# The walls of block 0 multiplied in attention's last slot, its y and the constants loaded there; the turns of q and of k wait for their own parts

### Which function is being tuned?

```python
x = x + tanh(g_xattn[0]) * layer(layernorm(x), pos, ...)   # 2 x 1024 tokens, 2048 features (H = 512, C = 4)
x = x + tanh(g_ffn[0]) * (layernorm(x) @ sign) * softplus(scale)

def layer_forward(hidden_states, ...):
    qkv_in = rat_read(hidden_states, attn_read_w, attn_read_g, attn_read_b, 3)
    attn_out = attention(qkv_in, qkv_w, position_ids)       # 16 heads of 32, causal
    hidden_states = rat_write(hidden_states, attn_out, attn_wod_w, attn_wab_w, attn_wab_b, attn_du_w, attn_du_b)
    ...                                                     # rat_read, gated MLP with M = 2048, rat_write

def rat_write(res, y, wod_w, wab_w, wab_b, du_w, du_b):
    o_d = y @ wod_w.T                                       # the "walls": 520 rows of wod_w
    A_B = y @ wab_w.T + wab_b                               # and 112 of wab_w, 632 in all
    delta = softplus(o_d[..., H:] @ du_w.T + du_b)
    ...                                                     # A_bar, B_bar from delta and A_B
    return (hs * A_full + out * B_full).reshape(b, l, H * C)
```

### What does the change do?

The low part of q waits for q's high part alone. Turning q waits for q's two parts, turning k (first at j = 2) for k's. The constants of the block phase are loaded at attention's start, the split walls stored in slot 1, block 0's y loaded at slot 12 and split by GpSimd at its last pair, into space of turned operands that are no longer read. In the last slot, at steps 1, 3, 5, 7 and 9, TensorE multiplies one group of 12 wall matmuls each, and VectorE copies it out a step later. The block phase begins block 0 with the expansions; its loads of hidden pieces come ahead of y 1 and of the walls. The semaphores of block 0's walls are incremented at the phase's start.

```diff
...
@@ attention_phase
+        YH, YL = (nc.alloc_sbuf_tensor_at(f"y_first_{n}", [P, HC, T], F32R, offset=st_at + (6 * k + 2) * 4 * L) for k, n in enumerate(("high", "low")))
+        YIN = ARAW[:, :, 0:T]
+        WALL_AT = {1: 0, 3: 1, 5: 2, 7: 3, 9: 4}
+        WALL_BANK = (*TURN, *MX, TURN[0])
+        consts = [(t[n][:], io[n]) for n in ("expand", "read2", "read2_gb", "bias", "du_b")]
...
@@ attention_phase, sync
                 load_operands(1)
+                for dst, src in consts:
+                    eng.dma_start(dst, src).then_inc(const_y_in.sem, const_y_in.unit)
                 for n in range(PAIRS + 1):
...
+                    if n == PAIRS - 4:
+                        for a in range(2):
+                            eng.wait_ge(stored[a].sem, stored[a].at(PAIRS // 4 - 1, 2))
+                        eng.wait_ge(wall_y_cut.sem, wall_y_cut.at(k=2))
+                        eng.dma_start(YIN, io["y_v"][:, 0:HC, 0:T]).then_inc(const_y_in.sem, const_y_in.unit)
...
+                        if n == 1:
+                            eng.wait_ge(wall_y_cut.sem, wall_y_cut.at(k=2))
+                            eng.dma_start(io["wall_s"], ASPLIT[:].bitcast(F32)).then_inc(wall_out.sem, wall_out.unit)
...
                 store_heads(PAIRS - 1)
-                eng.wait_ge(wall_cut.sem, wall_cut.at(k=2))
-                eng.dma_start(io["wall_s"], ASPLIT[:].bitcast(F32)).then_inc(wall_out.sem, wall_out.unit)
                 eng.wait_ge(wall_out.sem, wall_out.at())
+                eng.wait_ge(const_y_in.sem, const_y_in.at(k=len(consts) + 1))
...
@@ attention_phase, gpsimd
                 for n in range(PAIRS):
                     take_v(n)
+                    if n == PAIRS - 1:
+                        eng.wait_ge(const_y_in.sem, const_y_in.at(k=len(consts) + 1))
+                        eng.wait_ge(sc.sem, sc.at(n - 2, 2 * NSC))
+                        eng.tensor_tensor(YH[:], YIN, ONE[:].unsqueeze(2).to_broadcast([P, HC, T]), ALU.mult).then_inc(wall_y_cut.sem, wall_y_cut.unit)
+                        eng.wait_ge(wall_y_cut.sem, wall_y_cut.at(k=3))
+                        eng.tensor_tensor(YL[:], YIN, YH[:].bitcast(F32), ALU.subtract).then_inc(wall_y_cut.sem, wall_y_cut.unit)
                     for e in range(2):
                         probe(n, e)
                         cut_weights(n, e)
...
@@ attention_phase, tensor
                 def turn(n, j):
                     e, which, half = j // 4, j // 2 % 2, j % 2
+                    if j in (0, 2):
+                        eng.wait_ge(high.sem, high.at(n, j + 2))
+                        eng.wait_ge(low.sem, low.at(n, j // 2 + 1))
                     if j == 0:
-                        eng.wait_ge(high.sem, high.at(n, 4))
-                        eng.wait_ge(low.sem, low.at(n, 2))
...
+                def wall_sum(g):
+                    eng.wait_ge(wall_y_cut.sem, wall_y_cut.at(k=4))
+                    for e in (row_dve, row_act):
+                        eng.wait_ge(e.sem, e.at(PAIRS - 1, 2))
+                    eng.wait_ge(mx_read.sem, mx_read.at(PAIRS - 1, NMX))
+                    if g == HC:
+                        eng.wait_ge(wall_read_other.sem, wall_read_other.at(k=1))
+                    rows = slice(g * P, (g + 1) * P) if g < HC else slice(H, WALL)
+                    out = ps[0:P if g < HC else ROWS, WALL_BANK[g], 0:T]
+                    step = 0
+                    for ic in range(HC):
+                        for k, y in ((0, YH), (0, YL), (1, YH)):
+                            mm = eng.matmul(out, ASPLIT[:, ic, k, rows], y[:, ic], start=step == 0, stop=step == 3 * HC - 1,
+                                            skip_group_check=True)
+                            step += 1
+                    mm.then_inc(wall_summed.sem, wall_summed.unit)
...
+                        if n == PAIRS and p in WALL_AT:
+                            wall_sum(WALL_AT[p])
...
@@ attention_phase, vector
                 def take_low(n, o):
-                    eng.wait_ge(high.sem, high.at(n, 4))
+                    eng.wait_ge(high.sem, high.at(n, 2 * o + 2))
...
+                def wall_out(g):
+                    eng.wait_ge(wall_summed.sem, wall_summed.at(k=g + 1))
+                    if g < HC:
+                        ins = eng.tensor_copy(t["out_1"][:, g], ps[:, WALL_BANK[g], 0:T])
+                    else:
+                        eng.wait_ge(const_y_in.sem, const_y_in.at(k=len(consts) + 1))
+                        ins = eng.tensor_scalar(t["small_first"][:], ps[0:ROWS, WALL_BANK[g], 0:T], t["bias"][:, 0:1], None, ALU.add)
+                    ins.then_inc(wall_read_other.sem, wall_read_other.unit)
...
+                        if n == PAIRS and p - 1 in WALL_AT:
+                            wall_out(WALL_AT[p - 1])
...
@@ block_phase, sync
-                for dst, src in consts:
-                    eng.dma_start(dst, src).then_inc(const.sem, const.unit)
...
@@ block_phase, gpsimd
-                    load_y(0)
-                    load_walls(0)
-                    load_y(1)
                     for c in range(3):
                         load_h(0, c)
+                    load_y(1)
+                    load_walls(0)
                     store_h(0, 0)
...
@@ block_phase, tensor
-                eng.wait_ge(const.sem, const.at(k=len(consts)))
+
+                eng.sem_inc(proj.sem, proj.unit)
...
                 def first_write(v):
-                    if v != 1:
+                    if v > 1:
                         yield from walls(v)
                     yield from first_factors(v)
                     if v == 0:
                         yield from walls(1)
...
@@ block_phase, scalar
-                eng.wait_ge(const.sem, const.at(k=len(consts)))
+                for e in (yh, small_0, o_0):
+                    eng.sem_inc(e.sem, e.unit)
...
@@ block_phase, vector
-                eng.wait_ge(const.sem, const.at(k=len(consts)))
+                eng.sem_inc(yl.sem, yl.unit)
...
```

More of the change, by code:

```diff
@@ L725, in attention_phase @@
         S = [sb(f"stack_{n}", [P, KT, 2, STACK], F32R) for n in "qk"]
+        st_at = (nc.sbuf_base + 31) // 32 * 32
         ST = [[[sb(f"turned_{n}{a}{e}", [STACK + 1, L], F32R) for e in range(2)] for a in range(3)] for n in "qk"]
@@ L771, in attention_phase @@
         probed, judged = ev("probed", per=4), ev("judged", per=2)
-        weight_cut, wall_cut = ev("weight_cut", per=4), ev("wall_cut", per=2)
-        other, summed = ev("other", per=6), ev("summed")
+        weight_cut, wall_y_cut = ev("weight_cut", per=4), ev("wall_y_cut", per=4)
+        const_y_in = ev("const_y_in", unit=16)
+        wall_summed, wall_read_other = ev("wall_summed", per=HC + 2), ev("wall_read_other", per=HC + 5)
         def past(eng, count, i, k=1):
@@ L886, in _ @@
                         eng.wait_ge(wall_in.sem, wall_in.at())
-                        eng.tensor_tensor(ASPLIT[:, :, 0], ARAW[:], ONE[:].unsqueeze(2).to_broadcast([P, HC, WALL]), ALU.mult).then_inc(wall_cut.sem, wall_cut.unit)
-                        eng.wait_ge(wall_cut.sem, wall_cut.at(k=1))
-                        eng.tensor_tensor(ASPLIT[:, :, 1], ARAW[:], ASPLIT[:, :, 0].bitcast(F32), ALU.subtract).then_inc(wall_cut.sem, wall_cut.unit)
+                        eng.tensor_tensor(ASPLIT[:, :, 0], ARAW[:], ONE[:].unsqueeze(2).to_broadcast([P, HC, WALL]), ALU.mult).then_inc(wall_y_cut.sem, wall_y_cut.unit)
+                        eng.wait_ge(wall_y_cut.sem, wall_y_cut.at(k=1))
+                        eng.tensor_tensor(ASPLIT[:, :, 1], ARAW[:], ASPLIT[:, :, 0].bitcast(F32), ALU.subtract).then_inc(wall_y_cut.sem, wall_y_cut.unit)
             @block.tensor
@@ L991, in _ @@
                 weigh(PAIRS - 1, NSC - 1)
-                eng.wait_ge(other.sem, other.at(k=2))
-                eng.matmul(ps[:, 0, 0:1], t["ones_h"][:], OTHER[:, 0:1], start=True, stop=True).then_inc(summed.sem, summed.unit)
+                eng.wait_ge(wall_read_other.sem, wall_read_other.at(k=HC + 3))
+                eng.matmul(ps[:, 0, 0:1], t["ones_h"][:], OTHER[:, 0:1], start=True, stop=True).then_inc(wall_summed.sem, wall_summed.unit)
             @block.scalar
@@ L1124, in _ @@
                             head_out(n - 1, 0, (p - 8) // 2)
+                        if n == PAIRS and p - 1 in WALL_AT:
+                            wall_out(WALL_AT[p - 1])
                 for e in range(2):
                     head_out(PAIRS - 1, 1, e)
-                steps = 0
+                steps = HC + 1
                 def step(ins):
@@ L1132, in step @@
                     steps += 1
-                    ins.then_inc(other.sem, other.unit)
-                    eng.wait_ge(other.sem, other.at(k=steps))
+                    ins.then_inc(wall_read_other.sem, wall_read_other.unit)
+                    eng.wait_ge(wall_read_other.sem, wall_read_other.at(k=steps))
                 eng.wait_ge(judged.sem, judged.at(PAIRS - 1, 2))
@@ L1138, in _ @@
```

(48 more changed lines are left out.)

### Where does the old version spend its time?

How to read it: one execution, slowest core, us unless ns; L and a number is a source line. 1 busy time by engine, 2 the same in 40 slices (tenths; PEclk the granted TensorE clock), 3 DMA queues, 4 the chain that set the end, 5 groups by cost and what they waited for, 6 DMA issues and landing times.

```text
span 2337.3 us, 25217 instructions
## 1 busy us (share of the span) xinstructions
PE 2051.7 (88%) x9650; PEld 1399.8 (60%) x9650; DVE 1409.1 (60%) x1548; ACT 979.1 (42%) x1372; POOL 409.9 (18%) x322
## 2 busy tenths in 40 slices
PE   2689995999999995449999999999999999999998
PEld 0244554555555553226866777777777777766786
DVE  3567767677767650874944845946738747658300
ACT  3556651677777772325235243026133143340200
POOL 0000005555555540000000000110001110011111
PEclk8799996999999996779999999999999999999999
DMA  8748435665666645133745765975747765568665
GB/s 203 160 104 189 106 75 201 225 223 205 215 219 210 224 177 199 54 130 129 270 163 225 264 228 155 260 227 192 281 173 221 236 229 203 225 210 261 157 177 144
DMA packets 180458, 452.92 MB, mean 194 GB/s; under 512 B 64118, under 2 KB 64374, under 8 KB 164974
## 3 DMA queue, kind: packets, MB, share of 16 engines
q1 hardware_dynamic: 145854, 311.67, 40.4%
q0 software_dynamic: 32752, 129.41, 19.4%
q10 hardware_dynamic: 1728, 10.18, 1.2%
HBM read 304.04 MB, written 147.16 MB: 193 GB/s over the span
## 4 chain that ended last, share of the span: by engine, by line
PE 49%; DVE 5%; DMA 4%; ACT 2%; issue 1%; POOL 0%; SPq 0%; POOLq 0%; DVEq 0%; ACTq 0%
PE ps L1697 18%; PE ps L1510 8%; PE ps L1511 8%; PE ps L1512 8%; PE ps L1529 3%; DMA sign_h<-sign_h_scratch 2%; DMA up<-up_s_scratch 1%; PE ps L1568 1%; PE ps L1577 1%; DVE Y L2000 1%; PE ps L1618 1%; ACT L1726 1%; PE ps L1606 1%; DMA wall_a<-wall_s_scratch 1%; ACT E_mlp L1749 0%
## 5 line engine op out<-in xcount | busy, mean ns | idle before, releaser
L1697 PE MATMUL ps<-XH,sign_h 128*128 128x512 f32 x768 | 313.0, 408 | 7.5 <-DMA sign_h<-sign_h_scratch 7.4
L1697 PE MATMUL ps<-XL,sign_h 128*128 128x512 f32 x768 | 300.4, 391 | 0.0
L1084 DVE TENSOR_REDUCE maxes<-ps 128x1 f32<-128x512 f32 (+3 forms) x384 | 208.2, 554 | 118.6 <-PE ps L924 86.6
L1510 PE MATMUL ps<-ZH,up 128*128 128x512 f32 x512 | 219.2, 428 | 14.0 <-DVE ZL L2025 9.0
L1511 PE MATMUL ps<-ZL,up 128*128 128x512 f32 x512 | 202.3, 395 | 0.0
L1512 PE MATMUL ps<-ZH,up 128*128 128x512 f32 x512 | 202.2, 395 | 0.0
L1017 ACT ACTIVATE probs<-ps 128x512 f32<-128x512 f32 (+3 forms) x384 | 167.4, 485 | 42.4 <-PE ps L949 28.0
L1697 PEld LDWEIGHTS ps<-XH,sign_h 128*128 128x128 f32 x768 | 144.7, 188 | 55.1 <-issue 14.8
L965 PE MATMUL ps<-probs,v_ones 128*64 128x512 f32 (+3 forms) x768 | 174.5, 534 | 0.0
L921 PE MATMUL ps<-turned_k,turned_q 96*128 96x512 f32 (+3 forms) x384 | 160.0, 430 | 12.0 <-DVE maxes L1084 10.4
L1697 PEld LDWEIGHTS ps<-XL,sign_h 128*128 128x128 f32 x768 | 144.9, 189 | 35.0 <-issue 6.2
(11 more groups left out here) (306 smaller groups left out, 4230.6 us busy)
## 6 DMA issues: line engine op xcount, KB each, us to landing
sign_h<-sign_h_scratch SPq DMA_DIRECT2D x256, 256.0 KB, 3.6
up<-up_s_scratch SPq DMA_DIRECT2D x58, 1024.0 KB, 6.5
proj<-proj_s_scratch SPq DMA_DIRECT2D x58, 632.0 KB, 4.0
X<-in_x POOLq DMA_DIRECT2D x16, 1024.0 KB, 15.4
xn_scratch<-X SPq DMA_DIRECT2D x16, 1024.0 KB, 14.3
sign_raw<-in_sign SPq DMA_DIRECT2D x32, 512.0 KB, 7.7
sign_h_scratch<-sign_high SPq DMA_DIRECT2D x32, 512.0 KB, 3.5
sign_l_scratch<-sign_low SPq DMA_DIRECT2D x32, 512.0 KB, 4.9
```

What stands on the lines that cost most here:

```text
L1084: eng.tensor_reduce(MAXES[:, e, q, k0 // T:k0 // T + 1], ps[:, MX[m % 2], 0:w], AX.X, ALU.max).then_inc(mx_read.sem, mx_read.unit)
L1510: eng.matmul(out_ap, lh, rh, start=start, stop=False, skip_group_check=True)
L1697: mm = eng.matmul(ps[:, sign_bank(m)], s[q][:, f], x[:, n], start=n + w == 0, stop=n == NF - 1 and w == len(operands) - 1, skip_group_chec ...
```

### How long did it take before?

| | before |
|---|---|
| median of 3 runs | 2332.64 us |
| profiled execution, its time / its span | 2339.19 / 2337.3 us |
| PE busy, share of the span | 2051.7 us, 88% |
| DVE / ACT / POOL busy | 1409.1 / 979.1 / 409.9 us |
| 760 to 770 us: PE busy, granted clock | 8.68 us, 0.92 |
| 790 to 800 us: PE busy, granted clock | 8.67 us, 1.00 |
| 800 to 840 us: PE busy, granted clock | 37.92 us, 0.96 |
| 872 to 880 us (last slot): PE busy, granted clock | 6.73 us, 0.63 |
| 892 to 905 us: PE busy, granted clock | 0.59 us, 0.50 |
| 905 to 916 us: PE busy, granted clock | 0.00 us, 0.50 |
| four weighing matmuls of 128x512 together, at 829.74 us / at 834.09 us | 1.97 / 1.08 us |
| sign_other, the last result of attention | starts at 893.95 us, 0.15 us |
| first work of the next phase / GpSimd's first issue in it | 901.50 / 902.96 us |

### What did the forecast say?

TensorE was taken as the bound, pausing in attention only where another engine is late and standing still before block 0. 2332.6 - 18 - 3 - 21 + 1 gave about 2291 us, between 2272 and 2311 us.

### What happened to the run time?

Run time went down by 2.4%.

The changed kernel takes 2278.23 us (median of 4 runs, 2276.10 to 2282.28); the kernel before, timed beside it, 2334.99 us (2330.42 to 2343.60). The ratio is 0.9762, with a 95% interval of 0.9727 to 0.9797: 56.8 us less. The forecast was 2291 us within 2272 to 2311.

What follows compares the result with a forecast made beforehand.

Steps and rivals of the forecast that it cites:

- two gains of 21 us each: Attention's turns: 18 us of pause plus 3 us of half-clock time; way into block 0: 46 - 12 - 13 = 21 us.
- The turn's pause: Ahead of turning q in a slot, TensorE idles 1.33 us; fifteen turns at 1.2 us give about 18 us.
- The clock behind the pause: Weighing matmuls after the turn of q run partly at half clock; 3 us of that counted as gain.
- The way from the last weighing to block 0: From attention's last weighing to block 0's first expansion, 46 us shrink to about 12 us.
- perhaps 4 us: Boundary between attention and the block phase expected to remain after the change, part of the about 12 us.
- The walls in the last slot: The walls' 16.2 us move into attention's last slot, partly filling TensorE's short pauses, and add 12 to 13 us.
- The early loads and GpSimd's two passes over y: Early stores and loads during attention, with GpSimd's two passes over y, cost 1 us at most.
- The way to the other side: Denser attention gets a lower clock, mean about 0.96 to 0.87: 54 us more, about 2346 us; slower overall 0.03.

Runs made afterwards that it cites:

- run 7: Not a run's label: the text reads "in the profiled run", then "7 of 13 steady slots"; the profiled run is of the kernel before, median 2334.99 us.
- a kernel without walls that held the full clock there: The kernel before with VectorE making k's low part one step earlier, right behind q's, all waits kept: 2336.64 us against 2338.89 us, ratio 0.9995.

### Why was the prediction right in direction and range, and 13 us short?

The prediction had two gains of 21 us each, 42 us together less 1 us of cost. Measured were 56.8 us. The forecast time, 2291 us, is 13 us too high and not 16 us, because it started from a median of 2332.6 us for the kernel before, which came to 2335.0 us when timed beside the change.

- **Main cause of the outcome.** TensorE no longer stands still at two places. The first is a pause of 1.33 us in each slot, ahead of the turn of q, which waited for k's low part without need; it also brought on stretches at half clock. With the split waits of the turns alone the kernel was 29.9 us faster (2307.10 against 2336.98 us). The second is the way from attention's last weighing to block 0's first expansion, which fell from 46.0 to 8.4 us for 9.0 us more in the last slot. With the walls, y, store and constants alone the kernel was 27.2 us faster (2309.79 against 2336.98 us). The two add up to the whole.
- **The turn's pause: right, a little short.** The prediction read an idle time of 1.33 us in each of 15 slots, as TensorE waited for k's low part before turning q, and counted 1.2 us of it as gain, 18 us in all. Measured, a slot at full clock fell from 29.87 to 28.37 us. That is 1.50 us in 13 steady slots, 19.5 us. What it gave in the other two slots can't be told from their spread of 67.0 to 75.6 us.
- **The clock behind the pause: the step that was mis-sized.** The prediction counted 3 us in all for the half-clock time that follows the pause. In the profiled run 7 of 13 steady slots had such a stretch and took 1.46 us more each, 10.2 us together (7 x 1.46). In the four profiles without the pause, 52 steady slots, none had one. The number could have been read beforehand: cut into slots, the profile before shows lengths of 29.87 and 31.33 us at clocks of 1.00 and 0.95.
- **The way from the last weighing to block 0: right, a little short.** The prediction let 46 us shrink to about 12 us; 8.4 us were measured. Its assumed boundary of "perhaps 4 us" was 1.7 us. With the store of the split walls put back behind the last heads, that wait was 7.6 us again: this store alone was worth 5.9 us. The remaining 31.7 us are the constants' load, y's load and split, the walls' load and the walls themselves, which the trace shows gone as one stretch; they were not tried one by one.
- **The walls in the last slot: the cost came out 3 us lower, in part by luck.** Forecast were 12 to 13 us more in that slot, 9.0 us were measured. At full clock the cost was nearly as forecast: the changed kernel's stretch of 56.0 us against 44.5 us in a kernel without walls that held the full clock there, 11.6 us. With 55 of the 60 matmuls left out the stretch took 44.9 us, which makes 0.202 us for each, close to their pitch of 0.232 us. The rest is the clock: the kernel before took 47.0 us there, 2.5 us more than the 44.5 us, with 8 us at a clock of 0.63. The prediction did not count on that, and the low clock in this slot comes in some profiles and not in others.
- **The early loads and GpSimd's two passes over y: 1 us forecast, none seen.** The slot of y's load took 28.4 us like all others. Slots 0 and 1 took 5.1 us longer than before, but they did so (75.3 us) with the split waits alone too, where nothing is loaded early, and took only 68.9 us in the kernel with five wall matmuls, which has all the early loads.
- **The way to the other side did not come.** The prediction feared that a denser attention would be granted a lower clock. Its steady slots went from a mix of 1.00 and 0.95 to 1.00 throughout.

### What carries over to other kernels?

Where an engine waits for two products at once and uses one first, look for the idle time ahead of it in every round; splitting the wait showed no cost here and gave 1.5 us per round, and as much again in every round in which the clock had fallen after the pause. Cut the trace into rounds at a repeated event before pricing a change: here two lengths of the same round, at two clocks, showed that the pause cost more than its own length. Before making an operand earlier on VectorE, look at what GpSimd does at that moment: k's low part, started 1.2 us earlier here, still ended 0.56 us behind GpSimd's operation, and nothing was gained (2336.64 against 2338.89 us). Before a boundary between phases, look at which store was issued last.

### What did the runs show of the hardware?

**A short pause can bring the half clock.** A wait of 1.3 us in some 30 us, with TensorE busy for 93% of the slot, was followed by a stretch at half clock in 7, 7 and 1 of 13 slots in three profiles with the pause, and in 0 of 52 slots in the four without it. The profile with 1 of 13 was the fastest of its kernel's ten runs. The Trainium skill's page "TensorE: Matmul & The Clock Gate", section "HAM oscillation — how this bites in real kernels", describes a kernel that falls back to the slow clock at each of its longer waits for a DMA; here it happened behind 15 of 39 waits of 1.3 us. What decides which pause is followed by it stays open.

**VectorE's two-input operation waits for GpSimd's.** A subtraction of 128x512 elements on VectorE takes 0.68 us at its shortest. Beside a GpSimd operation that had begun 0.40 us earlier and took 1.86 us it took 2.02 us, and beside one that had begun 1.58 us earlier it took 0.85 us; both ended 0.54 to 0.56 us behind GpSimd's.

**The clock comes up at different times.** In slots 0 and 1 TensorE starts at half clock, and those two slots took 67.0 to 75.6 us over seven profiles of nearly the same program there (67.0, 68.5, 68.9, 70.4, 71.2, 75.3 and 75.6 us). In the kernel before the clock was full from 418 us on; in the changed one it was still 0.50 at 428 us, though its rows show TensorE busy for all of the 20 us before:

```profile
408.00:428.00 20.00, 20.00 (x66) 12.14 (x66) 7.77 (x16) 8.94 (x19) 13.55 (x7) 0.50 0.54 191
```

Both changed and unchanged turns are among the short ones, so this is not charged to the change.
